# Norm parts split from PSUM, the second sequence's norm earlier at the stage heads, and experts chosen on the logits

## What was changed

The rounded part and the rest are both made from PSUM. `xt` is kept before them where it is first read (mixtures), after them in two attentions, and not at all in the windowed one. Router matmuls come ahead of the wait for the parts. Root and normalising of sequence 1 stand earlier at the heads. In the capacity mixtures the six experts are chosen on the logits, one half of the tokens at a time; one exponential over all tokens follows, its sum is taken on VectorE, and the weights are split after the first pairs and picks. The last sum signals its first half by itself.

```diff
 class Norm:
     def high(self, act, s, c):
-        wait(act, self.kept[s], c + 1)
-        act.activation(g.xh[:, c, cut], g.xt[:, c, cut], ACT.Copy).then_inc(self.c["high"].sem, 1)
+        src, dst = self.turn(s, c), self.g.xh[:, c, s * SEQ:(s + 1) * SEQ]
+        wait(act, self.c["turned"], (s * NC + c + 1) * (NT // 2))
+        op = act.activation(dst, src, ACT.Copy) if self.gamma is None else \
+            act.activation(dst, src, ACT.Copy, scale=self.gamma[:, c:c + 1])
+        op.then_inc(self.c["high"].sem, 1)
     def low(self, dve, s, c):
-        dve.tensor_tensor(g.xl[:, c, cut], g.xt[:, c, cut], g.xh[:, c, cut].bitcast(F32), ALU.subtract) \
+        src, high, dst = self.turn(s, c), g.xh[:, c, cut].bitcast(F32), g.xl[:, c, cut]
+        op = dve.tensor_tensor(dst, src, high, ALU.subtract) if self.gamma is None else \
+            dve.scalar_tensor_tensor(dst, src, self.gamma[:, c:c + 1], high, ALU.mult, ALU.subtract)
     def parts_scalar(self, act, s):
-        for c in range(NC):
-            self.keep(act, s, c)
-            self.high(act, s, c)
+        for kept in (True, False) if self.xt_first else (False, True):
+            for c in range(NC):
+                if not kept:
+                    self.high(act, s, c)
+                elif self.xt:
+                    if not self.xt_first:
+                        wait(act, self.c["low"], s * NC + c + 1)
+                    self.keep(act, s, c)
 # dense mixture: TensorE, ScalarE, VectorE
-        norm.wait_parts(pe, 0)
         logits(0)
+        norm.wait_parts(pe, 0)
...
         split(1)
+        if prior.turned_first:
+            act.preload_act_table(ACT.Sqrt)
+        norm.root(act, 1)
         act.preload_act_table(ACT.Sigmoid)
...
-            if u == 0:
-                norm.root(act, 1)
-                act.preload_act_table(ACT.Silu)
...
+        norm.normalise(dve, 1)
         product(0)
         inner_low(0)
         route(0)
-        norm.normalise(dve, 1)
...
-            if u == TURN + 1:
+            if u == TURN:
                 norm.parts_vector(dve, 1)
 # attention: ScalarE, VectorE
-        swap_halves(0, 0, 0)
-        norm.root(act, 1)
+        if prior.turned_first:
+            act.preload_act_table(ACT.Sqrt)
+            swap_halves(0, 0, 0)
+            norm.root(act, 1)
+        else:
+            norm.root(act, 1)
+            swap_halves(0, 0, 0)
...
+        norm.normalise(dve, 1)
         out_low(0, 0)
         rotate(0, 0, 0)
-        norm.normalise(dve, 1)
         rotate(0, 0, 1)
 # capacity mixture: TensorE
+        logits(0)
         pe.wait_ge(c["sw_low"].sem, 1)
         shared(0)
-        logits(0)
...
         shared(3)
+        count_places()
         shared(4)
-        count_places()
         shared(5)
...
+                if isinstance(i, int) and i == LOOPS and n == BODY - 1 and t == NT // 2 - 1:
+                    last.then_inc(c["summed"].sem, 1)
 # capacity mixture: ScalarE
         shared_silu(0)
+        norm.parts_scalar(act, 1)
         shared_high(0)
-        norm.parts_scalar(act, 1)
...
-        act.wait_ge(c["peak"].sem, 1)
-        for t in range(NT):
-            last = act.activation(score[:, t, 0:NE1], banks[:, 0, t * NE1:(t + 1) * NE1], ACT.Exp,
-                                  bias=peak[:, t:t + 1], accum_out=sums[:, t:t + 1])
+            if n == 2:
+                act.wait_ge(c["peak"].sem, 1)
+                act.activation(wrest[:, :, :], wrest[:, :, :], ACT.Exp).then_inc(c["expd"].sem, 1)
+                act.preload_act_table(ACT.Silu)
 # capacity mixture: VectorE
+        def choose(s):
+            cut, bank = slice(s * HT, (s + 1) * HT), banks[:, s, 0:HT * NE1].rearrange("p (t e) -> p t e", e=NE1)
+            dve.wait_ge(c["logits"].sem, s + 1)
+            link(dve.tensor_copy(score[:, cut, 0:NE1], bank))
+            for t in norm.tiles(s):
+                op = dve.max(top[:, t, :], score[:, t, 0:NE1])
+            link(op)
+            op = dve.tensor_tensor(wrest[:, cut, :], score[:, cut, 0:NE1],
+                                   top[:, cut, 0:1].broadcast_to([P, HT, NE1]), ALU.subtract)
+            if s == 1:
+                op.then_inc(c["peak"].sem, 1)
+            link(dve.memset(top[:, cut, TOP1:], SENTINEL))
+            for t in norm.tiles(s):
+                op = dve.match_replace(left[:, t, :], top[:, t, :], score[:, t, :], FLOOR)
+            link(op)
+            link(dve.tensor_scalar(maskb[:, cut, :], left[:, cut, 0:NE1], FLOOR / 2, None, ALU.is_lt))
...
-        shared_product(0)
         norm.normalise(dve, 1)
         norm.wait_xn(dve)
+        shared_product(0)
+        choose(0)
         norm.parts_vector(dve, 1)
+        count_ahead(1, HT + 1)
         shared_product(1)
+        choose(1)
+        count_ahead(HT + 1, NT)
         shared_product(2)
         shared_product(3)
...
         pairs(0, 0, 0)
         pairs(0, 0, 1)
         picks(0, 0)
+        split_weights()
+        rest_of_tokens()
         slot(0, -1)
...
-        wait(dve, c["summed"], NG1)
         for t in range(0, NT, 2):
+            wait(dve, c["summed"], NG1 + t // (NT // 2))
```

More of the change, by code:

```diff
@@ L136, with __init__ @@
               "kept_first": NC, "kept_second": NC, "high": NC * NSEQ, "low": NC * NSEQ}
-    def __init__(self, st, g, turn, after=None, gamma=None, again=False, split=True):
-        self.g, self.turn, self.after, self.gamma, self.again, self.split = g, turn, after, gamma, again, split
+    def __init__(self, st, g, turn, after=None, gamma=None, again=False, xt=True, xt_first=True):
+        self.g, self.turn, self.after, self.gamma, self.again = g, turn, after, gamma, again
+        self.xt, self.xt_first = xt, xt_first
         earlier = {n: st.nr for n in self.TOTALS}
         earlier["high"] = earlier["low"] = max(st.nr - 1, 0)
+        earlier["kept_first"] = earlier["kept_second"] = g.keeping
+        g.keeping += xt
         self.c = {n: Count(st.nc, n, earlier[n] * total, g.norm[n]) for n, total in self.TOTALS.items()}
@@ L208, in high @@
     def high(self, act, s, c):
-        g, cut = self.g, slice(s * SEQ, (s + 1) * SEQ)
-        wait(act, self.kept[s], c + 1)
-        act.activation(g.xh[:, c, cut], g.xt[:, c, cut], ACT.Copy).then_inc(self.c["high"].sem, 1)
+        src, dst = self.turn(s, c), self.g.xh[:, c, s * SEQ:(s + 1) * SEQ]
[3 more added lines that the diff above has]
+        op.then_inc(self.c["high"].sem, 1)
     def low(self, dve, s, c):
@@ L215, in low @@
         wait(dve, self.c["high"], s * NC + c + 1)
-        dve.tensor_tensor(g.xl[:, c, cut], g.xt[:, c, cut], g.xh[:, c, cut].bitcast(F32), ALU.subtract) \
-            .then_inc(self.c["low"].sem, 1)
+        src, high, dst = self.turn(s, c), g.xh[:, c, cut].bitcast(F32), g.xl[:, c, cut]
+        op = dve.tensor_tensor(dst, src, high, ALU.subtract) if self.gamma is None else \
+            dve.scalar_tensor_tensor(dst, src, self.gamma[:, c:c + 1], high, ALU.mult, ALU.subtract)
+        op.then_inc(self.c["low"].sem, 1)
     def parts_scalar(self, act, s):
-        for c in range(NC):
-            self.keep(act, s, c)
-            self.high(act, s, c)
+        for kept in (True, False) if self.xt_first else (False, True):
[6 more added lines that the diff above has]
+                    self.keep(act, s, c)
     def parts_vector(self, dve, s):
@@ L264, in selective_scan @@
     wide = g.banks[:, 4:8, :].rearrange("p (k s) n -> p k (s n)", k=2)
-    norm = Norm(st, g, lambda s, k: wide[:, k, s * SEQ:(s + 1) * SEQ], after=lambda t: (g.arrived[t // (NT // 2)], 16),
-                split=False)
+    norm = Norm(st, g, lambda s, k: wide[:, k, s * SEQ:(s + 1) * SEQ], after=lambda t: (g.arrived[t // (NT // 2)], 16))
     st.after = lambda t: (c["left"], t // 2 + 1)
@@ L609, in _ @@
                 logits(1)
-            if u == NU0 - 1:
-                norm.wait_parts(pe, 1)
             if u == NU0 + TURN:
@@ L623, in _ @@
                 norm.wait_xt(pe, 1)
+                norm.wait_parts(pe, 1)
             if u == TURN + 1:
@@ L626, in _ @@
             if u == NU0 + TURN:
-                st.next.norm.wait_xt(pe, 0)
+                st.next.norm.wait_parts(pe, 0)
+                if st.next.norm.xt:
+                    st.next.norm.wait_xt(pe, 0)
             down(u)
@@ L756, in _ @@
                 st.next.norm.normalise(dve, 0)
-            if u == NU0 + TURN + 1:
+            if u == NU0 + TURN:
                 st.next.norm.parts_vector(dve, 0)
@@ L846, in attention @@
     banks = g.banks
-    norm = st.norm = Norm(st, g, lambda s, k: banks[:, (0 if s else 6) + k, :], after=prior.after, gamma=gamma, again=again)
+    norm = st.norm = Norm(st, g, lambda s, k: banks[:, (0 if s else 6) + k, :], after=prior.after, gamma=gamma, again=again,
+                          xt=not PAIRED, xt_first=False)
     st.after = lambda t: (c["left"], t // 2 + 1)
@@ L1504, in capacity_mixture @@
     gu_full, d_full = ([c[f"{w}_{n}"] for n in ("first", "second", "third", "fourth")] for w in ("gu", "d"))
```

(75 more changed lines are left out.)

## The computation

```python
x = x + scan(ln(x))              # selective scan, 16 states
x = x + ffn0(ln(x))              # 16 experts, 8 of them by sigmoid scores, 2 shared
x = x + mqa(ln(x))               # 16 heads, one k/v head, its own layernorm with gamma on top
x = x + ffn0(ln(x))
x = x + gqa(ln(x))               # 16 heads, 4 k/v heads, causal
x = x + ffn1(ln(x))              # 64 experts, 6 by softmax scores, an expert takes its first 32 tokens
x = x + mha_window(ln(x))        # 16 heads, window of 128
x = x + ffn1(ln(x))

def ffn1(x):
    scores = softmax(x @ gate_w.T)
    topk_w, topk_i = top_k(scores, 6)
    # place of a token in its expert = how many earlier tokens chose it; those beyond CAP=32 are dropped
    y = w_down[e](silu(x @ w_gate[e]) * (x @ w_up[e]))      # per expert, FF = 176
    return sum(topk_w * y) + silu(x @ sw_gate) * (x @ sw_up) @ sw_down
```

## Baseline

| what | value |
|---|---|
| time, median of 3 runs (lowest to highest) | 1851.41 us (1850.69 to 1851.79) |
| the profiled execution: its time / its span | 1852.99 us / 1851.2 us |
| TensorE matmul busy | 1671.3 us (90%) |
| TensorE weight load busy | 1346.0 us (73%) |
| VectorE busy | 1335.6 us (72%) |
| ScalarE busy | 1023.1 us (55%) |
| GpSimd busy | 660.0 us (36%) |
| granted TensorE clock, mean | 0.963 |
| chain that ended last | PE 67%, DVE 18%, ACT 8%, issue 6% |

### Its profile

The page is one execution under the profiler, slowest core; times in us unless marked ns, Lnnn a source line. Parts: engine busy times, 40 slices in busy tenths (PEclk is TensorE's granted clock), DMA queues, the critical chain, the costliest instruction groups (busy, mean ns, idle before and its releaser), DMA issues.

```text
span 1851.2 us, 34297 instructions
## 1 busy us (share of the span) xinstructions
PE 1671.3 (90%) x10911; PEld 1346.0 (73%) x10912; DVE 1335.6 (72%) x2830; ACT 1023.1 (55%) x2200; POOL 660.0 (36%) x604
## 2 busy tenths in 40 slices
PE   3877999899999999989999989899699999897998
PEld 1223788777777988867777778677588888786776
DVE  7996777788886577777778755765688888756664
ACT  4654543478775454357777745211588788734111
POOL 1664320266663132026556530100355555421000
PEclk7998999999999999999999999999899999999999
DMA  1000220000001022000000033398011000033695
GB/s 62 2 1 23 71 69 1 12 18 20 20 11 35 18 80 67 1 12 24 23 14 23 4 125 95 117 255 241 24 29 28 28 29 23 0 125 95 179 257 151
DMA packets 34895, 111.51 MB, mean 60 GB/s; under 512 B 4992, under 2 KB 18544, under 8 KB 27888
## 3 DMA queue, kind: packets, MB, share of 16 engines
q1 hardware_dynamic: 32424, 92.96, 16.6%
q10 hardware_dynamic: 2376, 17.30, 3.4%
HBM read 109.19 MB, written 1.05 MB: 60 GB/s over the span
## 4 chain that ended last, share of the span: by engine, by line
PE 67%; DVE 18%; ACT 8%; issue 6%; ACTq 0%; DVEq 0%; DMA 0%; POOL 0%; SPq 0%; POOLq 0%
PE banks L1033 7%; PE banks L1009 4%; PE banks L1743 4%; PE banks L1679 3%; PE banks L583 3%; PE banks L585 3%; PE banks L584 3%; PE banks L988 3%; PE banks L989 2%; PE banks L990 2%; PE banks L1047 2%; PE banks L1048 2%; PE banks L940 2%; PE banks L1049 2%; PE banks L942 2%
## 5 line engine op out<-in xcount | busy, mean ns | idle before, releaser
L1457 POOL TENSOR_TENSOR xn<-xn 128x512 f32<-128x512 f32 x132 | 171.5, 1299 | 254.4 <-DVE xn L1341 254.4
L1443 POOL TENSOR_SCALAR prob<-prob,recip 128x256 f32<-128x256 f32 (+2 forms) x256 | 228.3, 906 | 69.4 <-DVE recip L1325 69.3
L1217 ACT ACTIVATE prob<-banks,peak 128x256 f32<-128x256 f32 (+3 forms) x384 | 190.2, 501 | 105.1 <-DVE peak L1316 96.0
L1033 PE MATMUL banks<-pt,v 128*128 128x256 f32 (+3 forms) x768 | 203.2, 407 | 6.9 <-ACT pt L1152 6.9
L1033 PEld LDWEIGHTS banks<-pt,v 128*128 128x128 f32 x768 | 143.6, 189 | 73.5 <-issue 33.0
L1316 DVE TENSOR_REDUCE peak<-banks 128x1 f32<-128x256 f32 (+3 forms) x384 | 161.5, 448 | 17.5 <-PE banks L992 15.8
L988 PE MATMUL banks<-k_hi,q_hi 128*128 128x256 f32 (+2 forms) x384 | 152.5, 397 | 21.2 <-DVE k_lo L1332 20.6
L1428 POOL TENSOR_TENSOR wq_lo<-wq,wq_hi 128x256 fp32r<-128x256 f32 x48 | 36.2, 754 | 317.7 <-ACT wq_hi L1167 317.7
L1009 PE MATMUL banks<-ident,prob 128*128 128x128 f32 x864 | 141.6, 281 | 3.2 <-DVE pt L1150 3.2
L681 POOL TENSOR_TENSOR w_parts<-raw,w_parts 128x768 fp32r<-128x768 f32 x36 | 67.2, 1867 | 157.8 <-ACT w_parts L637 157.8
L1341 DVE TENSOR_TENSOR xn<-xn,ropes 128x512 f32<-128x512 f32 x138 | 122.3, 886 | 0.0
(11 more groups left out here) (249 smaller groups left out, 5032.7 us busy)
## 6 DMA issues: line engine op xcount, KB each, us to landing
wgu<-in_w_gu SPq DMA_DIRECT2D x32, 1408.0 KB, 14.8
wd<-in_w_d ACTq DMA_DIRECT2D x24, 704.0 KB
raw<-in_w SPq DMA_DIRECT2D x36, 384.0 KB, 3.1
wd<-in_w_d SPq DMA_DIRECT2D x8, 704.0 KB
wkv<-in_mha_kv SPq DMA_DIRECT2D x16, 256.0 KB, 2.7
wq<-in_mqa_q SPq DMA_DIRECT2D x16, 128.0 KB, 2.0
wo<-in_mqa_o SPq DMA_DIRECT2D x16, 128.0 KB, 2.1
wq<-in_gqa_q SPq DMA_DIRECT2D x16, 128.0 KB, 2.0
```

The source lines that it names most:

```text
L1033: last = pe.matmul(o_bank[:, x * P:to], v[:, s, x, at:at + P], pt[:, s, x, first:first + to - x * P], start=(j == 0), stop=(j == NQ - 1))
L1217: last = act.activation(prob[:, s, cols[t]:cols[t] + n], s_bank[gi][:, psum_col[t]:psum_col[t] + n], ACT.Exp, bias=peak[:, s, t:t + 1], ac ...
L1443: last = pool.tensor_scalar(part, part, recip[:, s, t:t + 1], None, ALU.mult)
L1457: pool.tensor_tensor(cosed_at(i, m, r), cosed_at(i, m, r), swap[:, r % 2, :], ALU.add) \
```

## Measured

New time over old: 0.9889, so faster.

The changed kernel takes 1829.36 us (median of 4 runs, 1826.19 to 1832.64) against 1851.05 us (median of 4 runs, 1844.93 to 1851.79): a ratio of 0.9889 with a 95% interval of 0.9876 to 0.9903, so 1.1% or about 21 us faster. That is 5 us more than the medians differ by (21.7 us): it was the fastest of the four, and the profiled execution of before (1852.99 us) lies above its four. What follows by places is read from this one pair.

What follows compares the result with a forecast made beforehand. TensorE, busy 90% of the span, was taken as the bound, so only its idle or slow stretches at stage heads could give time. Terms summed to 26.5 us, 23 kept: 1828 us, range 1818 to 1840.

Steps and rivals of the forecast that it cites:

- Capacity mixtures: Two capacity stage heads: half the choice done while VectorE idles, exponential off the path; about half of TensorE's idle, 9 us.
- The split of the weights under the down matmuls: In front of the first gather: about 9 us of VectorE work under 9 us of shared down matmuls, little cost.
- Ends of those stages: Ends of the two capacity stages: half the sum of 2.19 us overlaps the adding, 1 us each, 2 us.
- Attention heads: Three attention heads: two 0.6 us copies leave the chain, normalising precedes the rotation; 2.5, 2.5 and 4.5 us, together 9.5.
- Dense mixtures: Two dense mixtures: normalising moves into first gate and up matmuls, 2.5 us each; router overlap 1 us; together 6 us.
- The router matmuls ahead of the parts: First dense mixture: router matmuls also overlap the split, 1 us.
- The 3.5 us struck off the sum: Whole kernel: of the 26.5 us sum only 23 us kept, because chains hide behind one another.
- The way to slower: Seven stages: first gather waits for weights and token rest, ScalarE stands at heads; 3 us each, 1856 us; slower 0.03.

## Review

### Why the prediction was right

The forecast was 1828 us with 1818 to 1840; measured were 1829.36 us. The main cause of the gain: at the stage heads (the stretch from the end of one stage to the first gather or the first sum over values of the next) TensorE waits less for VectorE and runs a larger part of its matmuls at its full clock. Largest are the capacity heads, from 43.5 and 43.6 us to 38.2 and 38.9; with the capacity mixtures changed alone the kernel took 1836.28 us, two thirds of the gain by medians, of which a dense stretch of unchanged code holds 3.1 us in the profile. With everything changed but the capacity mixtures it took 1840.66 us. With all changed but root and normalising of the second sequence, which stood late again in the dense mixtures and attentions, it took 1836.26 us.

The forecast priced every term as TensorE wait. In the two profiles the places add up to 26.9 us, close to its sum of 26.5 us, but TensorE's idle time fell by 11.6 us only (179.9 to 168.3); 15.3 us came as the same matmuls in less busy time. So the number rests in part on luck: about half of the waits that it counted were there to be had, and the clock made up the rest.

- *Capacity mixtures, 9 us forecast for leaving the exponentials off the chain and choosing half of the experts early.* Measured 5.3 + 4.7 = 10.0 us, of which 3.7 and 3.2 us are idle time and the rest is the clock (0.92 to 0.96, in every profile with these mixtures changed). The mechanism held in part. In the first head TensorE's wait for the choice fell from 2.7 to 0.8 us, which is the forecast's step. A larger part, 2.3 us, is a wait for the normalised tokens of the second sequence: the change puts their normalising in front of the first product, and the forecast gave this nothing. Of the 1.9 us, 1.3 us are the early half: with both halves chosen late the wait was 2.1 us and the heads took 39.5 and 40.2 us. The exponentials and the earlier normalising in this stage were never put back by themselves, so how the other 4.0 and 3.4 us of the two heads divide is not shown.
- *The split of the weights under the down matmuls, "little cost".* Right in size, and not free. The changed kernel's chain of waits ends that head on VectorE (start us, us, what):

```profile
1150.07 3.71 DVE xh L1995 x2
1153.78 1.14 DVE pick L1983
...
1158.70 2.30 DVE xn_r L1973
...
1161.11 0.40 PE banks L1721 x4
```

  From the first pairs at 1150.07 to the last rest at 1161.0 VectorE needs 10.9 us, where 9 us were estimated; the pairs and picks take 4.85 us of it. TensorE waits 0.6 us for it in the first head and 1.8 us in the second.
- *Ends of those stages, 2 us.* The last one gave 1.4 us (5.2 to 3.8 us behind the last matmul). At the other the next norm's turning starts 0.4 us sooner.
- *Attention heads, 2.5, 2.5 and 4.5 us, for two copies off the chain of the parts and the normalising ahead of the rotation.* Measured 0.8, 4.1 and 5.1 us: 10.0 us against 9.5. The sum was right, the single terms were not, and the two steps did not do what they were priced for. Idle time fell by 0.3, 1.1 and 3.2 us, and that is the parts from PSUM alone: without them the three heads were idle for 28.7 us in sum, with them 22.8 us. The earlier normalising only moved a wait: with it late again the heads were idle for 20.9 us, less than with it. It shortened the heads all the same, from 97.1 to 92.9 us, through the clock. The waits for the parts, of which the forecast took its term, did not fall (12.1 us before, 12.7 us after); the wait for normalised tokens did.
- *Dense mixtures, 6 us.* Here a step failed. Measured are 4.0 us in length and 0.8 us in idle time. The forecast took 2.5 us in each for moving the normalising. In the first mixture the stretch became 3.9 us shorter, half of it idle time (4.5 to 2.6 us), half clock, and that is the move's doing: with it undone the wait of 3.1 us and the old 104.2 us were back. In the second the idle time of that stretch did not fall (4.4 us), and with the move undone it was 5.0 us. The router matmuls ahead of the parts, priced at 1 us in one mixture, stand in stretches that became 1.6 us shorter in each. Not counted at all was what the parts from PSUM cost: the down matmuls reuse the banks in which the next stage's norm was turned, and must now wait for the subtraction, not for a copy. That gave back 2.1 and 3.7 us. With these parts taken from the kept copy again the two stretches went from 65.6 and 67.2 us to 63.6 both, and the kernel took 1823.81 us.
- *The 3.5 us struck off the sum because chains hide behind one another.* They brought the forecast to the medians, which differ by 21.7 us, but not for that reason. In the pair of profiles the places add up to 26.9 us without any such loss; this pair lies 5 us further apart than the medians, because executions of one kernel differ by that much (the one before took 1845.32 to 1857.0 us in 13 of them, at mean clocks of 0.972 to 0.964).
- *How much of the clock's part is owed to the change.* In the capacity heads it came in all twelve heads that were changed and in none of the four that were not. In the first dense mixture the matmuls up to the next norm took 99.2 to 99.8 us in the three kernels with late normalising and 96.6 to 97.8 us in the five with early. But with the capacity mixtures alone changed, the second dense mixture, its code untouched, took 99.2 us instead of 102.3 at the same idle time. At equal mean clock (0.972) the two kernels took 1845.32 and 1829.66 us, some 16 us apart. What makes the clock stay up where no idle time went away stays open.
- *The way to slower* (waits for the rest in front of the first gather, and ScalarE held at the heads) was real but small: 0.6 and 1.8 us of wait in front of the first groups, and no wait of TensorE for ScalarE at the capacity and attention heads. Its own sum was off too: 3 us in each of seven stages are 21 us, which makes 1849 us of the 1828, not 1856.

In sum, reading the parts by themselves: the parts from PSUM gain at the attention heads (the windowed one was 40.2 us without them, 35.9 with) and lose nearly as much in the dense mixtures, since without them everywhere the kernel took 1831.2 us. The capacity mixtures carry two thirds of the gain, and the early normalising most of the rest: in the first dense mixture by less waiting and the clock, elsewhere nearly by the clock alone.

### What to carry to other kernels

Making the parts straight from PSUM shortens a chain only where nobody waits for the bank; where the next matmuls reuse it, copy it out first. Work on VectorE that depends on little can stand in front of what waits for a matmul: one wait of TensorE fell from 3.1 to 0.8 us by it, and one of 2.3 us went away. Check that the wait does not come back at the next step, as it did at the attention heads, where the wait for normalised tokens fell and that for their parts rose. When waits are removed, split the difference into idle and busy time of TensorE before giving each place its share, since a stretch can move by 3 us with its code untouched, and compare several kernels that share a step before calling a difference of clock luck.

### What the hardware showed beside this

The same subtraction takes very different times by where its operand lies while GpSimd adds. Before, in the windowed head, both operands in SBUF (start us, us):

```profile
1319.38 3.43 POOL L1457 TENSOR_TENSOR o<-o,xn 128x512 f32<-128x512 f32 x2
1320.50 2.85 DVE L216 TENSOR_TENSOR xl<-xt,xh 128x512 fp32r<-128x512 f32 x2 [0.52 <-ACT xh L211]
```

and in the changed kernel, one operand in PSUM:

```profile
1302.03 2.97 POOL L1475 TENSOR_TENSOR o<-o,xn 128x512 f32<-128x512 f32 x2
1302.54 1.28 DVE L222 TENSOR_TENSOR xl<-banks,xh 128x512 fp32r<-128x512 f32 x2
```

Two subtractions took 2.85 us beside GpSimd's additions from SBUF, and 1.28 us with a PSUM operand beside the same additions. The six subtractions of before that took over 1 us all overlapped work of GpSimd. Over the whole run one took up to 2.33 us before, with 0.69 us as the median, and never more than 0.69 us with the plain PSUM form. This is up to 1.6 of the 5.1 us gained in that head. The Trainium skill, "SBUF — State Buffer", section "Who interferes with whom", says that a VectorE instruction with two SBUF inputs contends with a GpSimd instruction that reads SBUF, and one with at most one SBUF input, outside VectorE's two-port modes, does not. These rows agree.

A new wait can cost nearly twice its length, or only its length. The 1.9 us in the second dense mixture came with 1.7 us of extra busy time for the same matmuls at a granted clock of 0.97 instead of 1.00; the wait of 2.1 us in the first mixture cost nothing of this kind (clock 1.00). In two of the other three kernels with these two waits it was the first mixture that paid. Of the eight places four paid; of the eight places without the wait none did.
